# A four-layer graph network on one core: PSUM operands in the filter pass, rotating banks in the key phase, grouped stores at the end

**Trace summary.** How to read it: one execution, slowest core, us unless ns; L and a number is a source line. 1 busy time by engine, 2 the same in 40 slices (tenths; PEclk the granted TensorE clock), 3 DMA queues, 4 the chain that set the end, 5 groups by cost and what they waited for, 6 DMA issues and landing times. The chain is left out here.

```text
span 4992.9 us, 68470 instructions
## 1 busy us (share of the span) xinstructions
PE 3556.6 (71%) x17818; PEld 2996.4 (60%) x17819; DVE 2159.4 (43%) x5772; ACT 1097.2 (22%) x1587; POOL 3282.5 (66%) x3317
## 2 busy tenths in 40 slices
PE   3769997775699999999674887887776333333335
PEld 1659997674388888888673555555554233333334
DVE  3964443335355555555453656555555400000002
ACT  2000000001311111111362655555554200000001
POOL 3877777773277777776101777777776477777772
PEclk9555555556755555555785867777676555555556
DMA  4521111113422222222102333333223111111111
GB/s 127 188 81 53 53 53 53 53 53 83 156 72 75 75 76 75 75 75 69 35 1 72 105 92 94 95 94 93 88 92 85 53 52 52 53 53 52 52 53 50
DMA packets 256997, 369.94 MB, mean 74 GB/s; under 512 B 57246, under 2 KB 176981, under 8 KB 256853
## 3 DMA queue, kind: packets, MB, share of 16 engines
q0 software_dynamic: 100352, 205.72, 14.3%
q1 hardware_dynamic: 156505, 162.73, 10.6%
HBM read 329.23 MB, written 39.00 MB: 74 GB/s over the span
## 5 line engine op out<-in xcount | busy, mean ns | idle before, releaser
L712 POOL DMA_INDIRECT m_rows<-table,m_idx x2352 | 2367.4, 1007 | 764.3 <-issue 713.9
L1063 PE MATMUL e_agg<-e_onehot,m_rows 128*128 128x16 f32 x1568 | 351.8, 375 | 608.8 <-DMA m_rows<-table,m_idx 608.8
L1063 PEld LDWEIGHTS e_agg<-e_onehot,m_rows 128*128 128x128 f32 x1568 | 341.8, 330 | 626.6 <-issue 626.6
L712 POOL DMA_INDIRECT m_more<-table,e_idx x480 | 453.7, 945 | 145.6 <-issue 144.8
L1003 PE MATMUL e_agg<-e_weights,m_ones 128*128 128x32 f32 x1568 | 481.6, 401 | 0.0
L1132 PE MATMUL e_z<-e_edge,e_w 128*128 128x512 f32 x392 | 283.7, 863 | 228.9 <-DVEq L1208 206.3
L1003 PEld LDWEIGHTS e_agg<-e_weights,m_ones 128*128 128x128 f32 x1568 | 428.4, 333 | 0.0
L1043 DVE TENSOR_TENSOR m_acc<-m_acc,e_agg 128x128 f32 x98 | 28.3, 289 | 883.9 <-PE e_agg L1063 883.9
L1002 PE MATMUL e_agg<-e_weights,m_more 128*128 128x16 f32 x1152 | 339.7, 375 | 77.4 <-DMA m_more<-table,e_idx 77.4
L1357 PE MATMUL e_x<-e_key,e_rows_T 128*128 x1568 | 370.2, 418 | 21.1 <-DMA e_key<-key_dram 21.1
L1002 PEld LDWEIGHTS e_agg<-e_weights,m_more 128*128 128x128 f32 x1152 | 311.4, 330 | 103.2 <-issue 103.2
(11 more groups left out here) (273 smaller groups left out, 5717.6 us busy)
## 6 DMA issues: line engine op xcount, KB each, us to landing
e_edge<-edge_T SPq DMA_DIRECT2D x98, 512.0 KB
m_rows<-table,m_idx POOLq DMA_INDIRECT x2352
lu_place<-lo_dram SPq DMA_DIRECT2D x49, 512.0 KB, 3.8
e_key<-key_dram SPq DMA_DIRECT2D x98, 256.0 KB
key_dram<-key_out SPq DMA_DIRECT2D x13, 1024.0 KB, 4.6
table<-m_rows SPq DMA_DIRECT2D x39, 256.0 KB, 2.3
m_more<-table,e_idx POOLq DMA_INDIRECT x480, 2.5
m_x<-x_dram SPq DMA_DIRECT2D x6, 768.0 KB, 8.4
```

The lines of the kernel that those rows point to most:

```text
L712: pool.indirect_dma_start(rows[:, t, :], None, table, bass.IndirectOffsetOnAxis(ap=idx[:, t:t + 1], axis=0)).then_inc(arrived, 16)
L1063: ins = pe.matmul(agg[at.b][:, ds(rel[t], W)], s.rows[at.r][:, t, :], s.onehot[at.b][:, t * W:(t + 1) * W], start=False, stop=(t == C - 1))
```

**Starting point.**

| what | us |
|---|---|
| time, median of 3 | 5006.71 |
| the profiled execution's own time | 4995.17 |
| its span in the trace | 4992.9 |
| POOL (GpSimd) busy over the span | 3282.5 (66%) |
| PE busy over the span | 3556.6 (71%) |
| DVE (VectorE) busy over the span | 2159.4 (43%) |
| POOL's waits for "issue" before gathers, 2700 to 3500 us | 161.8 in 531 waits, longest 0.3 |
| `message` (L1226) waiting for gathered rows, 2700 to 3500 us | 148.6 in 59 waits |
| a store of 256 KB (`table<-m_rows`), median to landing | 2.3 |
| mean gather, all passes but two (L712, x2352) | 1.007 |

**Task.**

```python
# layer 1 (attention, 4 heads): the keys of all nodes, before its pass over the edges
K = einsum('nd,hed->hne', h, Wk)
# layer 2 (filter): ssp(x) = softplus(x) - log(2)
hn = linear(h, W_node, b_node)
ef = ssp(linear(e, W_e1, b_e1))          # e: 100000 x 128
ef = ssp(linear(ef, W_e2, b_e2))
agg = segment_sum(hn[src] * ef, dst)
# layer 3 (perceptron): the end of the program
h = h + segment_sum(h[src], dst)
x = x + relu(h @ W1 + b1) @ W2 + b2
```

**Change tried.** Three parts. In the filter pass the two operations that took the maxima from PSUM into `top1` and `top2` are gone: the sums read `z1` and `z2` in PSUM themselves. `z1` is compared with `-b1`, and what is missing (`b1 - log 2`) is multiplied by `W_e2` once and added to `b2`. `z2` gets a second pair of banks; `z1` is freed after the sum. In the key phase eight banks rotate, three output buffers stand in for two, the loops are unrolled, and TensorE waits for a copy of two groups before, head by head. In the last phase each group's rows are stored when they are done, and the block with the one store is dropped.

```diff
 filter_edges, VectorE
+                v.tensor_scalar(neg_b1[:], b1[:], -1.0, None, ALU.mult).then_inc(shift_ready, 1)
+                v.tensor_scalar(shift1[:], b1[:].to_broadcast([P, 3]), -LOG2, None, ALU.add).then_inc(shift_ready, 1)
+                ch.step(v.tensor_tensor(b2[:], b2[:], agg[0][0:3, 0:P], ALU.add))
...
                     def first_filter(at):
-                        v.wait_ge(low1_chain, 2 * at.n + 1)
-                        v.tensor_scalar(top1[:], z1[:], b1[:], 0.0, ALU.add, ALU.max).then_inc(top1_ready, 1)
-                        v.wait_ge(top1_ready, at.n + 1)
+                        v.wait_ge(low1_ready, at.n + 1)
+                        v.scalar_tensor_tensor(filt1[at.b][:], z1[:], neg_b1[:], low1[at.b][:], ALU.max, ALU.add).then_inc(filt1_ready, 1)
+                        v.wait_ge(filt1_ready, at.n + 1)
                         v.sem_inc(z1_free, 1)
-                        v.wait_ge(low1_ready, at.n + 1)
-                        v.scalar_tensor_tensor(filt1[at.b][:], low1[at.b][:], -LOG2, top1[:], ALU.add, ALU.add).then_inc(filt1_ready, 1)
...
-                    def second_top(at):
-                        v.wait_ge(low2_chain, 2 * at.n + 1)
-                        v.tensor_scalar(top2[:], z2[:], 0.0, None, ALU.max).then_inc(top2_ready, 1)
...
                     def to_messages(at):
                         v.wait_ge(low2_ready, at.n + 1)
-                        v.tensor_tensor(top2[:], low2[at.b][:], top2[:], ALU.add).then_inc(soft_ready, 1)
+                        v.scalar_tensor_tensor(soft[:], z2[at.b][:], 0.0, low2[at.b][:], ALU.max, ALU.add).then_inc(soft_ready, 1)
...
-                    walk(v, wide, [(-1, to_messages), (1, first_filter), (0, second_top), (-2, add), (0, make)],
+                    walk(v, wide, [(-1, to_messages), (1, first_filter), (-2, add), (0, make)],
 key_phase, TensorE
-                with pe.Fori(0, k.NG) as g:
-                    pe.wait_ge(taken, HEADS * (g + 1))
+                for g in range(k.NG):
                     for h in range(HEADS):
-                        pe.matmul(key_ps[h][:], pair[:, h, :], m.hT[:, ds(g * GN, GN)], start=True, stop=True
+                        if g >= 2:
+                            taken = taken_low if h < 2 else taken_high
+                            pe.wait_ge(taken, 2 * (g - 2) + h % 2 + 1)
+                        pe.matmul(key_ps[(g * HEADS + h) % BANKS][:], pair[:, h, :], m.hT[:, g * GN:(g + 1) * GN], start=True, stop=True
 perceptron_output, SyncE
+                def keep(at):
+                    sp.wait_ge(y_free, at.n + 3)
+                    sp.dma_start(x_to.rearrange("(n p) d -> p n d", p=P)[:, ds(at.n * G4, G4), :],
+                                 m.x[:, ds(at.n * G4, G4), :]).then_inc(kept, 16)
```

More of the change, by code:

```diff
@@ L1072, in filter_edges @@
     E = C * P
-    SETUP = 14
+    SETUP = 15
     with ExitStack() as ctx:
@@ L1080, in filter_edges @@
         edge, low1, low2, filt1, message = two("edge"), two("low1_"), two("low2_"), two("filt1_"), two("message")
-        top1, top2 = sb("top1", [P, E], F32), sb("top2", [P, E], F32)
+        soft = sb("soft", [P, E], F32)
+        neg_b1, shift1 = sb("neg_b1", [P, 1], F32), sb("shift1", [P, 3], F32)
         z1 = ctx.enter_context(nc.psum_tensor("e2_z1", [P, E], F32))
-        z2 = ctx.enter_context(nc.psum_tensor("e2_z2", [P, E], F32))
+        z2 = [ctx.enter_context(nc.psum_tensor(f"e2_z2_{b}", [P, E], F32)) for b in range(2)]
         agg = [ctx.enter_context(nc.psum_tensor(f"e2_agg{n}", [P, 512], F32)) for n in range(2)]
@@ L1088, in filter_edges @@
         low1_ready, low2_ready, low1_free, low2_free = (sem(n) for n in ("low1_ready", "low2_ready", "low1_free", "low2_free"))
-        low1_chain, low2_chain, top1_ready, top2_ready = (sem(n) for n in ("low1_chain", "low2_chain", "top1_ready", "top2_ready"))
+        low1_chain, low2_chain, shift_ready, moved_ready = (sem(n) for n in ("low1_chain", "low2_chain", "shift_ready", "moved_ready"))
         filt1_ready, soft_ready, message_ready, onehot_ready = (sem(n) for n in ("filt1_ready", "soft_ready", "message_ready", "onehot_ready"))
@@ L1120, in _ @@
             def _(pe):
+                pe.wait_ge(consts, 64)
+                pe.wait_ge(shift_ready, 2)
+                pe.matmul(agg[0][0:3, 0:P], shift1[:], w2[:], start=True, stop=True).then_inc(moved_ready, 1)
                 pe.wait_ge(start, SETUP)
@@ L1137, in second_product @@
                         for half in range(2):
-                            pe.matmul(z2[:, half * 512:(half + 1) * 512], ones_b[:], b2_parts[:].rearrange("p g d -> p (g d)"),
+                            pe.matmul(z2[at.b][:, half * 512:(half + 1) * 512], ones_b[:], b2_parts[:].rearrange("p g d -> p (g d)"),
                                       start=True, stop=False)
@@ L1142, in second_product @@
                             cols = slice(t * P, (t + 1) * P)
-                            ins = pe.matmul(z2[:, cols], filt1[at.b][:, cols], w2[:], start=False, stop=(t % G4 == G4 - 1))
+                            ins = pe.matmul(z2[at.b][:, cols], filt1[at.b][:, cols], w2[:], start=False, stop=(t % G4 == G4 - 1))
                         ins.then_inc(z2_ready, 1)
@@ L1179, in second_low @@
                     act.wait_ge(low2_free, at.n + 1)
-                    low_part(at, z2, low2[at.b], 0.0, low2_chain, low2_ready)
+                    low_part(at, z2[at.b], low2[at.b], 0.0, low2_chain, low2_ready)
                 both_paths(act, m, lambda wide: walk(act, wide, [(1, first_low), (0, second_low)]))
@@ L1189, in _ @@
                 ch = Chain(v, start, 1)
+                v.tensor_scalar(neg_b1[:], b1[:], -1.0, None, ALU.mult).then_inc(shift_ready, 1)
+                v.tensor_scalar(shift1[:], b1[:].to_broadcast([P, 3]), -LOG2, None, ALU.add).then_inc(shift_ready, 1)
                 ch.add(v.memset(acc[:], 0.0))
+                v.wait_ge(moved_ready, 1)
+                ch.step(v.tensor_tensor(b2[:], b2[:], agg[0][0:3, 0:P], ALU.add))
                 ch.step(v.memset(b2_sum[:], 0.0))
@@ L1199, in _ @@
                 ch.close(SETUP - 1)
-                for free, count in ((s.agg_free, 2), (z1_free, 1), (z2_free, 1), (low1_free, 2), (low2_free, 2)):
+                for free, count in ((s.agg_free, 2), (z1_free, 1), (z2_free, 2), (low1_free, 2), (low2_free, 2)):
                     v.sem_inc(free, count)
@@ L1204, in first_filter @@
                     def first_filter(at):
-                        v.wait_ge(low1_chain, 2 * at.n + 1)
-                        v.tensor_scalar(top1[:], z1[:], b1[:], 0.0, ALU.add, ALU.max).then_inc(top1_ready, 1)
-                        v.wait_ge(top1_ready, at.n + 1)
+                        v.wait_ge(low1_ready, at.n + 1)
+                        v.scalar_tensor_tensor(filt1[at.b][:], z1[:], neg_b1[:], low1[at.b][:], ALU.max, ALU.add).then_inc(filt1_ready, 1)
+                        v.wait_ge(filt1_ready, at.n + 1)
                         v.sem_inc(z1_free, 1)
-                        v.wait_ge(low1_ready, at.n + 1)
-                        v.scalar_tensor_tensor(filt1[at.b][:], low1[at.b][:], -LOG2, top1[:], ALU.add, ALU.add).then_inc(filt1_ready, 1)
-                        v.wait_ge(filt1_ready, at.n + 1)
                         v.sem_inc(low1_free, 1)
-                    def second_top(at):
-                        v.wait_ge(low2_chain, 2 * at.n + 1)
-                        v.tensor_scalar(top2[:], z2[:], 0.0, None, ALU.max).then_inc(top2_ready, 1)
-                        v.wait_ge(top2_ready, at.n + 1)
-                        v.sem_inc(z2_free, 1)
                     def to_messages(at):
                         v.wait_ge(low2_ready, at.n + 1)
-                        v.tensor_tensor(top2[:], low2[at.b][:], top2[:], ALU.add).then_inc(soft_ready, 1)
+                        v.scalar_tensor_tensor(soft[:], z2[at.b][:], 0.0, low2[at.b][:], ALU.max, ALU.add).then_inc(soft_ready, 1)
                         v.wait_ge(soft_ready, at.n + 1)
+                        v.sem_inc(z2_free, 1)
                         v.sem_inc(low2_free, 1)
                         v.wait_ge(arrived(s, at), (at.turn + 1) * 16 * C)
-                        v.scalar_tensor_tensor(message[at.b][:], top2[:], -LOG2, s.rows[at.r][:].rearrange("p t d -> p (t d)"),
+                        v.scalar_tensor_tensor(message[at.b][:], soft[:], -LOG2, s.rows[at.r][:].rearrange("p t d -> p (t d)"),
                                                ALU.add, ALU.mult).then_inc(message_ready, 1)
@@ L1559, in sem @@
         return new_semaphore(self.nc, self.m, self.name + n)
[L1562 to L1570, removed]
 def add_to_x(v, m, g, y, bias, ch):
@@ L1682, in key_phase @@
         wq, wk, pair = a.sb("wq", [P, HEADS, P]), a.sb("wk", [P, HEADS, P]), a.sb("pair", [P, HEADS, P])
-        out = [a.sb(f"out{b}", [P, HEADS, GN]) for b in range(2)]
-        pair_ps = a.ps("pair_ps")
-        key_ps = [a.ps(f"key_ps{h}") for h in range(HEADS)]
```

(50 more changed lines are left out.)

**Forecast.** The prediction took GpSimd's gathers to bound the filter pass; 78 us there, 7 us in the key phase and about 8 us at the end made 93 us, so 5007 us would become 4914 us, range 4878 to 4985 us.

**After the run.** Faster: a run takes 2.3% less time than it did.

The changed kernel takes 4889.09 us (median of 4 runs, 4888.17 to 4892.85), the kernel before 5006.03 us beside it (4999.04 to 5007.83): 117 us less, a ratio of 0.977 with a 95% interval of 0.9754 to 0.9785. The profiled execution has a span of 4886.3 us, 106.6 us under that of before (the profiled execution of before was, with 4995.17 us, about 11 us shorter than the median).

| stretch | before, us | after, us | difference |
|---|---|---|---|
| start to the load of the key weights | 1260.7 | 1265.4 | +4.7 |
| to the first product of the softmax pass (key phase) | 96.1 | 84.8 | -11.3 |
| to the first gather of the filter pass | 1372.1 | 1373.5 | +1.4 |
| to the last message of the filter pass | 1108.3 | 1018.5 | -89.8 |
| to the first product of the perceptron | 1091.9 | 1091.0 | -0.9 |

The account below looks back on a forecast made before the run.

Parts of the forecast that it names:

- That two VectorE operations fewer a chunk give nothing by themselves: Filter pass: GpSimd never waits for a buffer, so sparing VectorE two operations gains nothing; the gather's duration counts.
- A chunk of 1024 edges from 10.9 to 10.1 us, 78 us in all: Filter pass: gathers no longer held by sums of two SBUF operands save 0.8 us in each of 98 chunks.
- Key phase, 7 us: Key phase: TensorE no longer waits for the previous group's last copy, about 0.6 us in 12 of 13 groups.
- End, 8 us: Last phase: the single store and its block cost 13 us; a 256 KB store lands in 2.3 us, saving about 8.
- The strongest way to the other side: Filter pass: later z1 release and TensorE's 0.71 clock make TensorE the bound, 11.3 us a chunk, 5027 us; slower given 0.03.
- The weaker rival: Filter pass: sums with a PSUM operand hold gathers up just the same; only 15 us saved, 4992 us; no separate chance.

**Why the prediction was right.**

The prediction was 4914 us in a range of 4878 to 4985; the change brought 117 us (5006.0 to 4889.1 us) where 93 were forecast. The mechanism was the one forecast; all three terms of the sum were too small.

**The main cause.** In the filter pass GpSimd issues one gather after another and sets the pace. A gather that starts while VectorE works on two SBUF tiles is held: it takes up to 2.0 us in place of 0.94 and ends 0.82 us behind VectorE's operation. Before, two softplus sums a chunk and the message read two SBUF tiles. The change made both sums read one operand from PSUM, so they hold nothing up: over the 784 gathers of the pass the mean fell from 1.101 to 0.988 us, which is 88.8 us, and the filter pass went from 1108.3 to 1018.5 us. That this is the cause, and not VectorE's freed time, is shown by two kernels that differ in one operand: with one more 1.22 us operation a chunk on two SBUF tiles the changed kernel took 4931.7 us, with the same operation reading one operand from PSUM 4874.5 us on the same chip. With the filter pass left as it was and the other two parts changed, the kernel took 4958.7 us against 4983.7 us for the kernel before on that chip, so the filter pass brings some 91 us of the 117.

The Trainium skill ("SBUF — State Buffer", section "Who interferes with whom") says that a VectorE instruction with two SBUF inputs contends with a GpSimd instruction that reads SBUF, that one with at most one SBUF input outside the two-port modes does not, and that the contended ports are an exclusive lock. If the gather, whose row numbers lie in an SBUF tile, counts as an instruction that reads SBUF, these two kernels had to differ by that rule, and the trace agrees: 1.80 us for the gather under the one, 0.94 us for the gather under the other. In the other direction the trace shows less than a lock: a message that started 0.1 us or more into a running gather took its 1.23 us as ever.

**That two VectorE operations fewer a chunk give nothing by themselves.** Right. An operation added to the changed kernel, with an operand in PSUM, cost nothing that the runs tell apart (0.978 of the kernel before with it, 0.977 without). VectorE's message waited for gathered rows in 87 of the 98 chunks.

**A chunk of 1024 edges from 10.9 to 10.1 us, 78 us in all.** The mechanism was right, the size was off: the stage gained 89.8 us. From the first gather to the last a chunk took 11.28 us before and 10.36 us after, so both lengths were taken too short, and the difference came out near because both erred the same way. The 10.9 us came from 74 GpSimd operations in one 100 us window (8 of 74 are 10.8 us); 2 of the 74 were copies of indices, so 8 gathers took 11.1 us there, and the window was a little faster than the pass. The forecast had looked at one gather under the sum of `z2`; the traces show 59.1 us of lengthened gathers under that sum and 32.8 us under the first, 0.94 us a chunk together. The new length was too short because a collision with the message, taken for an odd one, is frequent: in 98 chunks 53 gathers were held under it, for 32.6 us or 0.33 us a chunk. When the message, too, read one operand from PSUM, the gathers fell to 945 ns and the kernel by another 25 us.

**Key phase, 7 us.** It brought 11.3 us. The forecast took TensorE's wait between groups for about 0.6 us, a little less than one copy (0.69 us). The trace of before has TensorE idle 0.78 us between groups, and by the starts of their first products groups came 4.47 us apart before and 3.43 us after, 1.03 us less. Eleven such steps are 11.4 us. The step from the first group to the second took 0.7 us longer than before; TensorE's granted clock from 1270 to 1275 us, in the first group of both kernels, was 0.50 of 2.4 GHz after the change and 0.97 before. Together this is 10.7 us of the 11.3.

**End, 8 us.** It brought 11.2 us. The forecast set 13 us for the single store and its block against 2.3 us for a small store, which would be 10.7 us, and gave no reason for taking only 8. The last sum of before ended at 4978.2 us, not 4980, since the last two groups came 1.8 us apart; the store began 0.4 us later and took 13.2 us to land: 14.7 us from that sum to the end of the span, of which 3.6 us are left behind the last group.

**The strongest way to the other side** was a filter pass bound by TensorE, because the only banks of the first products (z1) are freed later and the clock was low; it put a chunk at 11.3 us, which is what a chunk had already taken before, and priced it by the 10.9 us that were too short. It did not come. TensorE's idle time before the first products, most of it until z1 was freed, became shorter, as their group in the page before and in the page after shows:

```profile
L1132 PE MATMUL e_z<-e_edge,e_w 128*128 128x512 f32 x392 | 283.7, 863 | 228.9 <-DVEq L1208 206.3
...
L1136 PE MATMUL e_z<-e_edge,e_w 128*128 128x512 f32 x392 | 256.3, 788 | 174.1 <-DVEq L1216 160.9
```

The mean granted clock from 3100 to 3200 us was 0.74 of 2.4 GHz, 0.71 before, and TensorE was 84% busy, 82% before. z1 is freed behind the message and one operation, as it was: the two-step filter of before gave z1 back after its first step, but the message came ahead of it then as well. The second pair of z2 banks was not needed for that either: with one pair TensorE waited 22 us for it in 950 us, and the kernel took 4882.8 us on a chip on which the kernel before took 4986.6, a ratio of 0.9785 against 0.977 with two pairs, within what the runs tell apart.

**The weaker rival**, that a sum with one PSUM operand holds gathers up just the same, is refuted by the 0.94 us gathers under these sums: none of those that started under them took more than 1.0 us.

**What to carry to other kernels.**

Where GpSimd issues gathers without a pause, look at the spread of their durations beside VectorE's operations: a gather that ends a fixed time (here 0.82 us) behind a VectorE operation was held by it, even if VectorE is far from busy (here 43% of the span). Here it paid to let VectorE read one of two operands from PSUM, and to leave an intermediate result there. Since VectorE waited for rows, one more operation of this kind cost nothing, so where it is not the bottleneck such a change may pay even for an added operation. The worth of such a change is read from the held engine's durations and not from the operations that VectorE is spared.

**What was not expected of the hardware.**

Whether a gather is held is decided in its first few hundredths of a microsecond. In the kernel with the extra operation on two SBUF tiles, the message held up the gather that started 0.12 us behind it, while in the next chunk the two started together and both ran almost undisturbed:

```profile
3106.14 1.23 DVE L1229 SCALAR_TENSOR_TENSOR e_message<-e_soft,m_rows 128x1024 f32<-128x1024 f32 x1 [4.85 <-DMA m_rows<-table,m_idx]
3106.26 1.92 POOL L712 DMA_INDIRECT m_rows<-table,m_idx  x1 [0.30 <-issue]
...
3117.74 0.94 POOL L712 DMA_INDIRECT m_rows<-table,m_idx  x1 [0.30 <-issue]
3117.76 1.24 DVE L1229 SCALAR_TENSOR_TENSOR e_message<-e_soft,m_rows 128x1024 f32<-128x1024 f32 x1 [3.63 <-DMA m_rows<-table,m_idx]
```

It is not simply the first to start that wins. Before the change a message started 0.02 us ahead of a gather (3101.34 and 3101.36 us) and held nothing up; it took 1.27 us itself. In the trace after the change all 14 gathers that started up to 0.042 us behind a message took 0.94 to 0.95 us, and the message 1.26 to 1.30 us in place of 1.23; those that started 0.046 us behind it took 2.0 us. A running gather holds VectorE only in its first hundredths: all 44 messages of that trace that started 0.1 us or more into a gather took 1.22 to 1.23 us. Why the line lies there is not shown.

After the change, with the gathers faster, the message still falls among them (3106.10 and 3106.66 us, gather 1.49 us). It lengthens gathers by 32.6 us in the pass, 30.7 us before; the kernel gained some 25 us when the message, too, read one operand from PSUM.
